# Row 0's first state built by square turns and transfers, and slot 0 reordered: the state product last, U5 behind row 1's mixing

## The chip, the cores and the metric

The kernel runs on 8 cores of one Trainium2 chip. Each core takes 2 of the 16 batch rows; nothing is exchanged between cores. The metric is the device time of one launch on the slowest core, in microseconds.

## The reference

The first layer is a normalised graph product with a residual; the second is three steps of a gated unit whose inputs are mixed by the same adjacency matrix (512 nodes, 256 features).

```python
def _lin(v, W, b):
    return einsum('...i,oi->...o', v, W) + b
h = maximum(_layernorm(x), 0)
x = x + (einsum('nm,bmd->bnd', adj, h) @ weight + bias)
h0 = h = maximum(_layernorm(x), 0)
for _ in range(3):
    a = einsum('nm,bmd->bnd', adj, h)
    av = concatenate([a, a], axis=-1)
    z = sigmoid(_lin(av, w3_w, w3_b) + _lin(h, u3_w, u3_b))
    r = sigmoid(_lin(av, w4_w, w4_b) + _lin(h, u3_w, u3_b))
    hv = tanh(_lin(av, w5_w, w5_b) + _lin(r * h, u5_w, u5_b))
    h = (1 - z) * h + z * hv
return x + h
```

## The kernel before

The three steps of the two rows are six slots, taken in turn: slot c does step c // 2 of row c % 2. Every fp32 product is three passes (high x high, low x high, high x low), so each operand is split by ScalarE (high part) and VectorE (low part) first. A slot mixes the state by the adjacency (24 products into `ps_a`), multiplies the state by U3 (into `ps_z`), the mixed rows by W4 (`ps_r`), W3 (added to `ps_z`) and W5 (`ps_v`), and r*h by U5 (added to `ps_v`), 12 products each. The mixing needs the state by nodes and the gates need it by features: each new state is turned by VectorE in 32x32 squares, and transfers from SyncE's and GpSimd's queues carry the squares to their places. The first state of row 0 is turned instead by TensorE (`turn_first`, 8 transposes between two passes of slot 0's mixing); that of row 1 by squares and transfers (`move_first`). Each engine runs its instructions in program order, and the order around slots 0 and 1 is what is rearranged below.

Of the kernel before, what the change touches and what calls it, by code (L numbers as in the profile page):

```python
# [20 lines left out]
def adjacency_blocks_kernel(nc, x, adj_t, l0_weight, l0_bias, gate_weights, u_weights, gate_biases, out):  # L21
# [14 lines left out]
    with ctx:  # L36
# [78 lines left out]
        first_moved = [sem(f"first_moved{q}") for q in range(2)]  # L115
# [16 lines left out]
        adj_done, proj_done, turned = sem("adj_done"), sem("proj_done"), sem("turned")  # L132
# [49 lines left out]
        def state_landed(engine, c):  # L182

            engine.wait_ge(near_moved[c], 16 * G * (G - 1))
            engine.wait_ge(opposite_moved[c], 16 * G)

        def move_first(engine, q):

            by_place = x2_squares[1].rearrange("p (e j n) -> p e j n", e=G, j=J)
            engine.wait_ge(first_squared, 1)  # L190
            for g in range(q * G // 2, (q + 1) * G // 2):
                for e in range(G):
                    engine.dma_start(outs[1][quadrant(e), :, tile(g)],
                                     by_place[quadrant(g), e, :, :]).then_inc(first_moved[q], 16)
# [16 lines left out]
        def _(sp):  # L211
# [20 lines left out]
            def move_state(c):  # L232
                sp.wait_ge(state_squared, c + 1)
                if c == 0:

                    sp.wait_ge(h_init, ROWS * J)
                else:

                    sp.wait_ge(nat_lo_ready, T * (4 + c))
                for e in range(G):  # L240
                    for g in (e, (e + 1) % G, (e - 1) % G):
                        sp.dma_start(landed_square(e, g), state_square(e, g)).then_inc(near_moved[c], 16)
# [10 lines left out]
            move_first(sp, 0)  # L253
# [14 lines left out]
        def _(pool):  # L268
# [29 lines left out]
            inverse_std(1, 1)  # L298
            inverse_std(2, 0)
            gate_sum(W4, 1)  # L300
            inverse_std(2, 1)
            gate_sum(W3, 0)
            gate_sum(W5, 2)

            pool.wait_ge(nat_lo_ready, T * 2 + T)
            weight_rest(pool, U3)
            weight_rest(pool, U5)
            pool.wait_ge(h_lo_ready, J)
            weight_rest(pool, W4)
            inverse_std(3, 0)  # L310
            inverse_std(3, 1)
            weight_rest(pool, W3)
# [3 lines left out]
            move_first(pool, 1)  # L316

            for c in range(BACKS):
# [7 lines left out]
                for e in range(G):  # L326
                    pool.dma_start(landed_square(e, (e + 2) % G),  # L327
                                   state_square(e, (e + 2) % G)).then_inc(opposite_moved[c], 16)

        @block.tensor  # L330
        def _(pe):
# [47 lines left out]
            def turn_first():  # L379

                pe.wait_ge(xn_ready, T * 2 + T)
                for j in range(J):
                    for t in range(T):
                        mm = pe.transpose(nodes_of(ps_z[j][:], t), xn[0][:, t, tile(j)], ident[:])  # L384
                    mm.then_inc(turned, 1)

            def slot(c):
                s = c % 2
                def state_part(j):

                    if c == 0:

                        pe.wait_ge(h_init, j + 1)
                    else:
                        pe.wait_ge(z_ready, J * (c - 1) + j + 1)
# [11 lines left out]
                if c == 0:  # L407

                    for j in range(J):
                        pe.wait_ge(a_lo_ready, j + 1)  # L410
                        for i in (HIHI, HILO):
                            if (j, i) == (0, HILO):
                                turn_first()
                            for k in range(T):
                                mix(2, 0, j, k, i, start=(i == HIHI and k == 0), stop=False)
                    for j in range(J):
                        for k in range(T):
                            mm = mix(2, 0, j, k, LOHI, start=False, stop=(k == T - 1))
                        mm.then_inc(adj_done, 1)
                order = (HIHI, LOHI, HILO) if c < ROWS else (HIHI, HILO, LOHI)  # L420
                for j in range(J if c > 0 else 0):
                    pe.wait_ge(a_lo_ready, J * (c + 1) + j + 1)
                    for i in order:
# [4 lines left out]
                if c < ROWS:  # L428
                    state_ready()
                    state_part(0)  # L430
# [3 lines left out]
                if c > 0:  # L434

                    pe.wait_ge(r_sum_ready, J * (c - 1) + J)
# [22 lines left out]
                for j in range(J if c < END else 0):  # L459
                    if c == 0:  # L460

                        pe.wait_ge(x2_ready, J + j + 1)
                    else:
                        pe.wait_ge(v_ready, J * (c - 1) + j + 1)
# [81 lines left out]
            for c in range(SLOTS):  # L546
                slot(c)

        @block.scalar
        def _(act):  # L550
# [32 lines left out]
            def first_state(s):  # L583
                for j in range(J):
                    if s == 0:
                        act.wait_ge(turned, j + 1)
                    else:
                        for moved in first_moved:
                            act.wait_ge(moved, 16 * G * G // 2)
                    act.activation(h[s][:, j, :], (ps_z[j][:], outs[1][:, j, :])[s], ACT.Relu).then_inc(h_init, 1)  # L590
# [10 lines left out]

            def slot(c):
                s = c % 2
                split_mixed(2 + c, 0)
                if c == 0:
                    split_weight(W3)
                split_mixed(2 + c, 1)
# [3 lines left out]
                if c == 0:  # L611
                    norm_second(3, 0)
                    norm_second(3, 1)
                    split_weight(W5)
                    act.wait_ge(gate_bias_ready, 1)
# [23 lines left out]
                if 0 < c < END:  # L639
                    turned_state(c - 1)  # L640
                if c < END:
# [4 lines left out]
                    if c == 0:  # L646
                        first_state(1)
# [37 lines left out]
            first_state(0)  # L685
            split_weight(W4)
            for c in range(SLOTS):
# [3 lines left out]
        def _(dve):  # L691
# [104 lines left out]

            def slot(c):
                s = c % 2
                split_mixed(2 + c, 0)
# [22 lines left out]
                if c == 0:  # L822
                    weight_rest(dve, W5)
# [7 lines left out]
                if c == 0:  # L831
                    norm_rest(3, 0)
                    norm_rest(3, 1)
# [5 lines left out]
                if 0 < c < END:  # L839
                    turned_state(c - 1)  # L840
                if c < END:
# [7 lines left out]
                    if c == 0:  # L849
                        split_state(1, 1)  # L850
# [81 lines left out]
            norm_row(2, 3)  # L932
            norm_rest(2, 0)
# [52 lines left out]
```

## Time and profile before

| what | value |
|---|---|
| device time, median of 3 runs | 148.06 us (147.97 to 148.18) |
| the profiled execution: its own time | 147.01 us |
| its span on the slowest core (all cores: 145.0 to 145.5) | 145.5 us |
| TensorE busy (PE) | 138.0 us, 95% of the span |
| VectorE busy (DVE) | 108.5 us, 75% |
| ScalarE busy (ACT) | 77.0 us, 53% |
| GpSimd busy (POOL) | 28.9 us, 20% |
| share of TensorE in the chain that ended last | 91% |
| TensorE's waits named by the trace | 1.9 us and 1.0 us, both before the first adjacency product |
| granted TensorE clock | full in all 40 slices (core means 0.992 to 1.0) |
| ScalarE, high part of a mixed half (L581), 128x512 | 596 ns |
| ScalarE, sigmoid of the reset sum (L618); tanh (L644) | 724 ns; 688 ns |
| VectorE, low part of a mixed half (L757); product with z (L844) | 687 ns; 694 ns |
| GpSimd, low part of one weight matrix (L199) | 1290 ns |
| SyncE, issue of 8 transfers of 32 KB into `outs` (from 37.75 us) | 6.12 us; 1.9 us from issue to landing |

The span is shorter than the device time, as the profile starts with the first instruction and ends with the last. TensorE has work in nearly every slice; VectorE and ScalarE have room on average, but each in its own program order. The lengths in the last five lines are means, or come from one stretch of the trace, of operations that occur again in the changed part. PE, DVE, ACT, POOL and SP are the names of the engines in the trace; a q behind them is the engine's queue of issued transfers.

### The profile page before, as it was taken

The page shows a single profiled execution, that of the slowest core. Times are in us where ns is not written, and L with a number is a line of the kernel's source. Part 1 is how long each engine was busy: PE and PEld are TensorE (multiplying, and loading weights), DVE is VectorE, ACT ScalarE, POOL GpSimd, SP SyncE. Part 2 cuts the span into 40 slices and gives each one's busy share as a digit, 9 for nine tenths or more (in the row PEclk, how much of TensorE's full clock was granted, in tenths as well). Part 3 has the DMA queues.
Part 4 walks back from the last instruction along what each step waited for, and adds up shares of the span by engine and source line. Part 5 has one row for each costly group of instructions (what it writes and reads, how often), then busy time and mean ns, then how long its engine had stood idle before and what let it go on. Part 6 is the DMA issues. An engine that isn't in the chain of part 4 may idle for free.

```text
span 145.5 us, 2541 instructions; the slowest of 8 cores (145.0 to 145.5 us)
## 1 busy us (share of the span) xinstructions
PE 138.0 (95%) x657; PEld 115.9 (80%) x657; DVE 108.5 (75%) x231; ACT 77.0 (53%) x140; POOL 28.9 (20%) x50
## 2 busy tenths in 40 slices
PE   4889999999999999999999999999999999999970
PEld 4677989888888888888888888888888888888960
DVE  1898999799997996949479685387771895446882
ACT  3395267656766644934339453396434673144550
POOL 2415209756470050000500005000050000000000
PEclk9999999999999999999999999999999999999999
DMA  4999204920040021110211102111012110030004
GB/s 100 233 265 312 104 5 53 124 41 0 27 106 20 0 74 53 53 41 0 81 54 45 38 9 70 47 54 45 0 36 76 39 52 18 0 144 0 7 0 144
DMA packets 9746, 9.36 MB, mean 64 GB/s; under 512 B 2306, under 2 KB 6916, under 8 KB 9732
## 3 DMA queue, kind: packets, MB, share of 16 engines
q1 hardware_dynamic: 8528, 7.62, 18.5%
q0 software_dynamic: 1200, 1.57, 6.0%
q8 instruction: 6, 0.10, 0.3%
q14 instruction: 8, 0.07, 0.2%
q10 hardware_dynamic: 4, 0.00, 0.0%
HBM read 4.46 MB, written 1.05 MB: 38 GB/s over the span
## 4 chain that ended last, share of the span: by engine, by line
PE 91%; DMA 4%; issue 1%; DVE 1%; SPq 1%; DVEq 0%; ACT 0%; ACTq 0%
PE ps_a L347 26%; PE ps_z L357 8%; PE ps_z L356 8%; PE ps_z L358 8%; PE ps_v L356 7%; PE ps_v L357 7%; PE ps_v L358 7%; PE ps_r L347 4%; PE ps_r L357 4%; PE ps_r L356 4%; DMA staging<-adj_t 4%; PE ps_r L358 4%; PE ps_z L371 2%; PE ps_v L371 2%; PE ps_z L384 1%
## 5 line engine op out<-in xcount | busy, mean ns | idle before, releaser
L327 POOL DMA_DIRECT2D staging<-staging x16 | 7.9, 498 | 58.5 <-DVE staging L793 58.5
L581 ACT ACTIVATE a_hi<-ps_a 128x512 fp32r<-128x512 f32 x14 | 8.3, 596 | 18.1 <-PE ps_a L347 18.1
L757 DVE TENSOR_TENSOR a_lo<-ps_a,a_hi 128x512 fp32r<-128x512 f32 x14 | 9.4, 687 | 8.9 <-ACT a_hi L581 8.9
L347 PE MATMUL ps_a<-adj_hi,nat_hi 128*128 128x512 f32 x56 | 15.6, 391 | 0.1
L347 PE MATMUL ps_a<-adj_lo,nat_hi 128*128 128x512 f32 x56 | 15.4, 391 | 0.0
L347 PE MATMUL ps_a<-adj_hi,nat_lo 128*128 128x512 f32 x56 | 15.3, 389 | 0.0
L618 ACT ACTIVATE r<-r,gate_bias 128x512 f32<-128x512 f32 x12 | 8.4, 724 | 11.8 <-DVE r L821 11.8
L821 DVE TENSOR_TENSOR r<-ps_r,hu 128x512 f32<-128x512 f32 x12 | 8.1, 687 | 8.1 <-PE ps_r L358 8.1
L844 DVE TENSOR_TENSOR v<-v,z 128x512 f32<-128x512 f32 x10 | 6.9, 694 | 8.4 <-ACT v L644 8.4
L644 ACT ACTIVATE v<-ps_v,gate_bias 128x512 f32<-128x512 f32 x10 | 6.9, 688 | 10.5 <-PE ps_v L358 10.5
L347 PEld LDWEIGHTS ps_a<-adj_hi,nat_hi 128*128 128x128 f32 x56 | 10.4, 188 | 2.5 <-issue 0.5
L347 PEld LDWEIGHTS ps_a<-adj_hi,nat_lo 128*128 128x128 f32 x56 | 10.5, 188 | 2.2
L347 PEld LDWEIGHTS ps_a<-adj_lo,nat_hi 128*128 128x128 f32 x56 | 10.4, 188 | 2.1
L358 PE MATMUL ps_z<-a_hi,w_lo 128*128 128x512 f32 (+1 forms) x28 | 10.5, 374 | 0.0
L356 PE MATMUL ps_z<-a_hi,w_hi 128*128 128x512 f32 (+1 forms) x28 | 10.5, 374 | 0.0
L357 PE MATMUL ps_z<-a_lo,w_hi 128*128 128x512 f32 (+1 forms) x28 | 10.5, 374 | 0.0
L356 PE MATMUL ps_z<-h_hi,w_hi 128*128 128x512 f32 x24 | 9.3, 389 | 0.0
L357 PE MATMUL ps_z<-h_lo,w_hi 128*128 128x512 f32 x24 | 9.3, 389 | 0.0
L358 PE MATMUL ps_z<-h_hi,w_lo 128*128 128x512 f32 x24 | 9.3, 389 | 0.0
L356 PE MATMUL ps_r<-a_hi,w_hi 128*128 128x512 f32 x24 | 9.3, 389 | 0.0
L357 PE MATMUL ps_r<-a_lo,w_hi 128*128 128x512 f32 x24 | 9.3, 389 | 0.0
L358 PE MATMUL ps_r<-a_hi,w_lo 128*128 128x512 f32 x24 | 9.3, 389 | 0.0
(117 smaller groups left out, 337.8 us busy)
## 6 DMA issues: line engine op xcount, KB each, us to landing
staging<-staging SPq DMA_DIRECT2D x48, 32.0 KB, 1.9
outs<-xs SPq DMA_DIRECT2D x40, 32.0 KB, 1.9
xs<-x SPq DMA_DIRECT2D x4, 256.0 KB, 5.3
staging<-adj_t SPq DMA_DIRECT2D x4, 256.0 KB, 6.2
w_sum<-gate_weights SPq DMA_DIRECT2D x3, 256.0 KB, 9.0
w_sum<-gate_weights POOLq DMA_DIRECT2D x3, 256.0 KB, 5.3
w_sum<-u_weights SPq DMA_DIRECT2D x2, 256.0 KB, 8.6
staging<-staging POOLq DMA_DIRECT2D x16, 32.0 KB, 1.7
```

The costliest lines, as they stand in the source:

```text
L327: pool.dma_start(landed_square(e, (e + 2) % G), state_square(e, (e + 2) % G)).then_inc(opposite_moved[c], 16)
L347: return pe.matmul(mix_bank[q][j][:], rows[s][:, k, tile(j)], columns[:, k, :], start=start, stop=stop, skip_group_check=True)
L356: pe.matmul(to, whi, hi[:, k, nodes], start=(start and k == 0), stop=False, skip_group_check=True)
L357: pe.matmul(to, whi, lo[:, k, nodes], start=False, stop=False, skip_group_check=True)
L358: mm = pe.matmul(to, wlo, hi[:, k, nodes], start=False, stop=(stop and k == J - 1), skip_group_check=True)
L371: return pe.matmul(to, rows[s][:, k, tile(t)], columns[:, W0, k, :], start=False, stop=(k == J - 1 and i == LOHI and t % HALF == HALF - 1) ...
L581: act.activation(to, sums, ACT.Copy).then_inc(a_hi_ready, 1)
L618: act.activation(r[:, j, :], r[:, j, :], ACT.Sigmoid, bias=gate_bias[:, BIAS_R, j:j + 1]).then_inc(r_ready, 1)
L644: act.activation(v[:, j, :], ps_v[j][:], ACT.Tanh, bias=gate_bias[:, BIAS_V, j:j + 1]).then_inc(v_ready, 1)
L757: dve.tensor_tensor(to, sums, high.bitcast(F32), ALU.subtract).then_inc(a_lo_ready, 1)
L821: dve.tensor_tensor(r[:, j, :], ps_r[j][:], hu[:, j, :], ALU.add).then_inc(r_sum_ready, 1)
L844: dve.tensor_tensor(v[:, j, :], v[:, j, :], z[:, j, :], ALU.mult).then_inc(zv_ready, 1)
```

## The change

Row 0's first state no longer passes through TensorE: VectorE turns row 0's normalised rows in squares (`first_squares(0)`), 16 transfers split over SyncE (9), GpSimd (4) and ScalarE (3) carry them into `outs[0]`, and ScalarE reads them there. Row 1's 16 transfers are split 8 and 8 between SyncE and GpSimd, as are those of each later state (12 and 4 before). Slot 0 has its own code: its order on TensorE is mixing, W4, W3, W5, U3 (now into `ps_a`, and kept apart from `ps_z`), then row 1's mixing, then slot 0's U5, then slot 1. VectorE adds the U3 part to z as it does to r. The order of the weight splits and of the small normalisation steps on ScalarE, VectorE and GpSimd moves with it. Declarations of semaphores are left out.

```diff
-            engine.wait_ge(near_moved[c], 16 * G * (G - 1))
-            engine.wait_ge(opposite_moved[c], 16 * G)
-        def move_first(engine, q):
-            by_place = x2_squares[1].rearrange("p (e j n) -> p e j n", e=G, j=J)
-            engine.wait_ge(first_squared, 1)
-            for g in range(q * G // 2, (q + 1) * G // 2):
-                for e in range(G):
-                    engine.dma_start(outs[1][quadrant(e), :, tile(g)],
-                                     by_place[quadrant(g), e, :, :]).then_inc(first_moved[q], 16)
+            engine.wait_ge(near_moved[c], 16 * G * G // 2)
+            engine.wait_ge(opposite_moved[c], 16 * G * G // 2)
+        first_shares = ((range(0, 9), range(12, 16), range(9, 12)), (range(0, 8), range(8, 16)))
+        def move_first(engine, s, q):
+            by_place = x2_squares[s].rearrange("p (e j n) -> p e j n", e=G, j=J)
+            engine.wait_ge(first_squared, s + 1)
+            for i in first_shares[s][q]:
+                g, e = i // G, i % G
+                engine.dma_start(outs[s][quadrant(e), :, tile(g)],
+                                 by_place[quadrant(g), e, :, :]).then_inc(first_moved[s][q], 16)
+        def first_landed(engine, s):
+            for moved, share in zip(first_moved[s], first_shares[s]):
+                engine.wait_ge(moved, 16 * len(share))
         def weight_rest(engine, w):
...
                 for e in range(G):
-                    for g in (e, (e + 1) % G, (e - 1) % G):
+                    for g in (e, (e + 1) % G):
                         sp.dma_start(landed_square(e, g), state_square(e, g)).then_inc(near_moved[c], 16)
...
-            move_first(sp, 0)
+            move_first(sp, 0, 0)
+            move_first(sp, 1, 0)
...
             inverse_std(1, 1)
+            gate_sum(W4, 1)
+            gate_sum(W3, 0)
+            weight_rest(pool, U3)
             inverse_std(2, 0)
-            gate_sum(W4, 1)
+            gate_sum(W5, 2)
             inverse_std(2, 1)
-            gate_sum(W3, 0)
-            gate_sum(W5, 2)
-            pool.wait_ge(nat_lo_ready, T * 2 + T)
-            weight_rest(pool, U3)
-            weight_rest(pool, U5)
-            pool.wait_ge(h_lo_ready, J)
+            pool.wait_ge(gate_bias_loaded, 16)
+            pool.tensor_tensor(gate_bias[:], bias_raw[:, 0], bias_raw[:, 1], ALU.add).then_inc(gate_bias_ready, 1)
+            move_first(pool, 0, 1)
             weight_rest(pool, W4)
+            weight_rest(pool, W3)
+            weight_rest(pool, W5)
             inverse_std(3, 0)
             inverse_std(3, 1)
-            weight_rest(pool, W3)
-            pool.wait_ge(gate_bias_loaded, 16)
-            pool.tensor_tensor(gate_bias[:], bias_raw[:, 0], bias_raw[:, 1], ALU.add).then_inc(gate_bias_ready, 1)
-            move_first(pool, 1)
+            weight_rest(pool, U5)
+            move_first(pool, 1, 1)
...
                 for e in range(G):
-                    pool.dma_start(landed_square(e, (e + 2) % G),
-                                   state_square(e, (e + 2) % G)).then_inc(opposite_moved[c], 16)
+                    for g in ((e + 2) % G, (e - 1) % G):
+                        pool.dma_start(landed_square(e, g), state_square(e, g)).then_inc(opposite_moved[c], 16)
...
-            def turn_first():
-                pe.wait_ge(xn_ready, T * 2 + T)
-                for j in range(J):
-                    for t in range(T):
-                        mm = pe.transpose(nodes_of(ps_z[j][:], t), xn[0][:, t, tile(j)], ident[:])
-                    mm.then_inc(turned, 1)
+            def first_slot():
+                for j in range(J):
+                    pe.wait_ge(a_lo_ready, j + 1)
+                    for i in (HIHI, HILO):
+                        for k in range(T):
+                            mix(2, 0, j, k, i, start=(i == HIHI and k == 0), stop=False)
+                for j in range(J):
+                    for k in range(T):
+                        mm = mix(2, 0, j, k, LOHI, start=False, stop=(k == T - 1))
+                    mm.then_inc(adj_done, 1)
+                for k in range(J):
+                    for parts, ready, mixed, mixed_ready in ((w_hi, w_hi_ready[W4], a_hi, a_hi_ready),
+                                                             (w_lo, w_lo_ready[W4], a_hi, a_hi_ready),
+                                                             (w_hi, w_hi_ready[W4], a_lo, a_lo_ready)):
+                        pe.wait_ge(ready, 1)
+                        pe.wait_ge(mixed_ready, J * 2 + k + 1)
+                        for j in range(J):
+                            mm = pe.matmul(ps_r[j][:], parts[:, W4, k, tile(j)], mixed[0][:, k, :],
+                                           start=(k == 0 and parts is w_hi and mixed is a_hi),
+                                           stop=(k == J - 1 and mixed is a_lo), skip_group_check=True)
+                            if k == J - 1 and mixed is a_lo:
+                                mm.then_inc(r_done, 1)
+                weights_ready(W3)
+                for j in range(J):
+                    pe.wait_ge(x2_ready, j + 1)
+                    weighted(ps_z[j], W3, j, a_hi[0], a_lo[0], True, True).then_inc(z_done, 1)
+                weights_ready(W5)
+                for j in range(J):
+                    pe.wait_ge(x2_ready, J + j + 1)
+                    weighted(ps_v[j], W5, j, a_hi[0], a_lo[0], True, False)
+                weights_ready(U3)
+                pe.wait_ge(h_hi_ready, J)
+                pe.wait_ge(h_lo_ready, J)
+                for j in range(J):
+                    weighted(ps_a[j], U3, j, h_hi[0], h_lo[0], True, True).then_inc(hu_done, 1)
+            def first_end():
+                weights_ready(U5)
+                pe.wait_ge(rh_hi_ready, J)
+                pe.wait_ge(rh_lo_ready, J)
+                for j in range(J):
+                    weighted(ps_v[j], U5, j, rh_hi, rh_lo, False, True).then_inc(v_done, 1)
             def slot(c):
                 s = c % 2
                 def state_part(j):
-                    if c == 0:
-                        pe.wait_ge(h_init, j + 1)
-                    else:
-                        pe.wait_ge(z_ready, J * (c - 1) + j + 1)
+                    pe.wait_ge(z_ready, J * (c - 1) + j + 1)
                     weighted(ps_z[j], U3, j, h_hi[s], h_lo[s], True, True).then_inc(hu_done, 1)
...
+                    if c == 1:
+                        pe.wait_ge(hu_copied, j + 1)
                     for i in order:
                         for k in range(T):
                             mm = mix(2 + c, s, j, k, i, start=(i == HIHI and k == 0),
                                      stop=(i == order[-1] and k == T - 1))
                     mm.then_inc(adj_done, 1)
                 if c < ROWS:
+                    first_end()
                     state_ready()
                     state_part(0)
                 state_part(1)
                 weights_ready(W4)
-                if c > 0:
-                    pe.wait_ge(r_sum_ready, J * (c - 1) + J)
+                pe.wait_ge(r_sum_ready, J * (c - 1) + J)
                 for k in range(J):
                     mixed_ready(2 + c, k)
...
                         mm.then_inc(proj_done, 1)
-            for c in range(SLOTS):
+            first_slot()
+            for c in range(1, SLOTS):
...
             def first_state(s):
-                for j in range(J):
-                    if s == 0:
-                        act.wait_ge(turned, j + 1)
-                    else:
-                        for moved in first_moved:
-                            act.wait_ge(moved, 16 * G * G // 2)
-                    act.activation(h[s][:, j, :], (ps_z[j][:], outs[1][:, j, :])[s], ACT.Relu).then_inc(h_init, 1)
+                first_landed(act, s)
+                for j in range(J):
+                    act.activation(h[s][:, j, :], outs[s][:, j, :], ACT.Relu).then_inc(h_init, 1)
...
+            def first_slot():
+                split_mixed(2, 0)
+                split_mixed(2, 1)
+                first_state(0)
+                norm_second(3, 0)
+                norm_second(3, 1)
+                for j in range(J):
+                    act.wait_ge(hu_done, j + 1)
+                    act.activation(hu[:, j, :], ps_a[j][:], ACT.Copy).then_inc(hu_copied, 1)
+                act.wait_ge(gate_bias_ready, 1)
+                for j in range(J):
+                    act.wait_ge(r_sum_ready, j + 1)
+                    act.activation(r[:, j, :], r[:, j, :], ACT.Sigmoid,
+                                   bias=gate_bias[:, BIAS_R, j:j + 1]).then_inc(r_ready, 1)
+                for j in range(J):
+                    act.wait_ge(rh_ready, j + 1)
+                    act.activation(rh_hi[:, j, :], r[:, j, :], ACT.Copy).then_inc(rh_hi_ready, 1)
+                def update_gate(j):
+                    act.wait_ge(z_sum_ready, j + 1)
+                    act.activation(z[:, j, :], z[:, j, :], ACT.Sigmoid,
+                                   bias=gate_bias[:, BIAS_Z, j:j + 1]).then_inc(z_ready, 1)
+                update_gate(0)
+                split_mixed(3, 0)
+                first_state(1)
+                update_gate(1)
+                split_mixed(3, 1)
+                for j in range(J):
+                    act.wait_ge(v_done, j + 1)
+                    act.activation(v[:, j, :], ps_v[j][:], ACT.Tanh,
+                                   bias=gate_bias[:, BIAS_V, j:j + 1]).then_inc(v_ready, 1)
+                for j in range(J):
+                    act.wait_ge(h_new, j + 1)
+                    act.activation(h_hi[0][:, j, :], h[0][:, j, :], ACT.Copy).then_inc(h_hi_ready, 1)
             def slot(c):
                 s = c % 2
-                split_mixed(2 + c, 0)
-                if c == 0:
-                    split_weight(W3)
-                split_mixed(2 + c, 1)
+                if c > 1:
+                    split_mixed(2 + c, 0)
+                    split_mixed(2 + c, 1)
                 for j in range(J):
                     act.wait_ge(hu_done, J * c + j + 1)
                     act.activation(hu[:, j, :], ps_z[j][:], ACT.Copy).then_inc(hu_copied, 1)
-                if c == 0:
-                    norm_second(3, 0)
-                    norm_second(3, 1)
-                    split_weight(W5)
-                    act.wait_ge(gate_bias_ready, 1)
                 for j in range(J):
                     act.wait_ge(r_sum_ready, J * c + j + 1)
                     act.activation(r[:, j, :], r[:, j, :], ACT.Sigmoid,
                     split_reset(1)
                     update_gate(0)
                 update_gate(1)
-                if 0 < c < END:
+                if c < END:
                     turned_state(c - 1)
-                if c < END:
                     for j in range(J):
                         act.wait_ge(v_done, J * c + j + 1)
                         act.activation(v[:, j, :], ps_v[j][:], ACT.Tanh,
                                        bias=gate_bias[:, BIAS_V, j:j + 1]).then_inc(v_ready, 1)
-                    if c == 0:
-                        first_state(1)
...
             norm_second(2, 1)
-            first_state(0)
             split_weight(W4)
-            for c in range(SLOTS):
+            split_weight(W3)
+            move_first(act, 0, 2)
+            split_weight(W5)
+            first_slot()
+            for c in range(1, SLOTS):
                 slot(c)
...
+            def first_squares(s):
+                dve.wait_ge(xn_ready, T * (2 + s) + T)
+                squares_of_nat(xn[s], x2_squares[s]).then_inc(first_squared, 1)
+            def first_slot():
+                def reset_sum(j):
+                    dve.wait_ge(hu_copied, j + 1)
+                    dve.wait_ge(r_done, j + 1)
+                    dve.tensor_tensor(r[:, j, :], ps_r[j][:], hu[:, j, :], ALU.add).then_inc(r_sum_ready, 1)
+                def update_sum(j):
+                    dve.wait_ge(z_done, j + 1)
+                    dve.tensor_tensor(z[:, j, :], ps_z[j][:], hu[:, j, :], ALU.add).then_inc(z_sum_ready, 1)
+                def keep_part(j):
+                    dve.wait_ge(z_ready, j + 1)
+                    dve.scalar_tensor_tensor(out=keep[:, j, :], in0=z[:, j, :], scalar=1.0, in1=h[0][:, j, :],
+                                             op0=ALU.subtract, op1=ALU.mult).then_inc(keep_ready, 1)
+                def update_product(j):
+                    dve.wait_ge(v_ready, j + 1)
+                    dve.tensor_tensor(v[:, j, :], v[:, j, :], z[:, j, :], ALU.mult).then_inc(zv_ready, 1)
+                split_mixed(2, 0)
+                split_mixed(2, 1)
+                norm_stats(3, 1)
+                for b in range(J):
+                    norm_var(3, b)
+                for b in range(J):
+                    norm_eps(3, b)
+                for b in range(J):
+                    norm_shift(3, b)
+                    for t in range(b * HALF, (b + 1) * HALF):
+                        norm_row(3, t)
+                split_state(0, 0)
+                first_squares(1)
+                norm_rest(3, 0)
+                norm_rest(3, 1)
+                reset_sum(0)
+                update_sum(0)
+                reset_sum(1)
+                for j in range(J):
+                    dve.wait_ge(r_ready, j + 1)
+                    dve.tensor_tensor(r[:, j, :], r[:, j, :], h[0][:, j, :], ALU.mult).then_inc(rh_ready, 1)
+                for j in range(J):
+                    dve.wait_ge(rh_hi_ready, j + 1)
+                    dve.tensor_tensor(rh_lo[:, j, :], r[:, j, :], rh_hi[:, j, :].bitcast(F32),
+                                      ALU.subtract).then_inc(rh_lo_ready, 1)
+                update_sum(1)
+                keep_part(0)
+                split_mixed(3, 0)
+                split_state(1, 1)
+                keep_part(1)
+                update_product(0)
+                split_mixed(3, 1)
+                update_product(1)
+                for j in range(J):
+                    dve.wait_ge(zv_ready, j + 1)
+                    dve.wait_ge(keep_ready, j + 1)
+                    dve.tensor_tensor(h[0][:, j, :], v[:, j, :], keep[:, j, :], ALU.subtract).then_inc(h_new, 1)
+                squares_of_state(0)
+                split_state(2, 0)
             def slot(c):
                 s = c % 2
-                split_mixed(2 + c, 0)
+                if c > 1:
+                    split_mixed(2 + c, 0)
                 if c == END:
...
                                           ALU.add).then_inc(out_ready, 1)
-                split_mixed(2 + c, 1)
-                if 0 < c <= ROWS:
+                if c > 1:
+                    split_mixed(2 + c, 1)
+                if c <= ROWS:
                     dve.wait_ge(x2_ready, J * (c - 1) + J)
...
                     squares_of_nat(x2[c - 1], x2_squares[c - 1]).then_inc(x2_squared, 1)
-                if c == 0:
-                    for b in range(J):
-                        norm_shift(3, b)
-                        for t in range(b * HALF, (b + 1) * HALF):
-                            norm_row(3, t)
-                    dve.wait_ge(xn_ready, T * 3 + T)
-                    squares_of_nat(xn[1], x2_squares[1]).then_inc(first_squared, 1)
                 for j in range(J):
                     dve.wait_ge(hu_copied, J * c + j + 1)
                     dve.wait_ge(r_done, J * c + j + 1)
                     dve.tensor_tensor(r[:, j, :], ps_r[j][:], hu[:, j, :], ALU.add).then_inc(r_sum_ready, 1)
-                if c == 0:
-                    weight_rest(dve, W5)
                 for j in range(J):
                     dve.wait_ge(r_ready, J * c + j + 1)
...
                     dve.wait_ge(z_ready, J * c + j + 1)
                     dve.scalar_tensor_tensor(out=keep[:, j, :], in0=z[:, j, :], scalar=1.0, in1=h[s][:, j, :],
                                              op0=ALU.subtract, op1=ALU.mult).then_inc(keep_ready, 1)
-                if 0 < c < END:
+                if c < END:
                     turned_state(c - 1)
-                if c < END:
                     for j in range(J):
                         dve.wait_ge(v_ready, J * c + j + 1)
...
-                    if c == 0:
-                        split_state(1, 1)
                     if c < BACKS:
...
             norm_row(2, 3)
+            first_squares(0)
             norm_rest(2, 0)
             norm_rest(2, 1)
             residual(1, 0)
             residual(1, 1)
-            split_state(0, 0)
             norm_stats(3, 0)
-            norm_stats(3, 1)
-            norm_var(3, 0)
-            norm_var(3, 1)
-            norm_eps(3, 0)
-            norm_eps(3, 1)
-            for c in range(SLOTS):
+            first_slot()
+            for c in range(1, SLOTS):
                 slot(c)
...
```

## Rows read from the trace of the kernel before

**Rows 1.** Chain of waits, slots 0 and 1: start us, us, engine, tile, line.

```profile
26.36 0.87 PE ps_z L384 x8
...
61.74 0.23 PE ps_v L356
```

**Rows 2.** Timeline, ScalarE, row 1's first state: start us, us, operation, shapes, count.

```profile
46.10 1.14 ACT L590 ACTIVATE h<-outs 128x512 f32<-128x512 f32 x2
...
47.15 1.14 ACT L593 ACTIVATE h_hi<-h 128x512 fp32r<-128x512 f32 x2
```

**Rows 3.** Timeline, VectorE, end of slot 0 and slot 1.

```profile
49.33 1.30 DVE L793 STREAM_TRANSPOSE staging<-h 128x512 f32<-128x512 f32 x2
...
52.92 1.42 DVE L782 STREAM_TRANSPOSE xs<-x 128x256 f32<-128x256 f32 x4
...
55.73 1.37 DVE L821 TENSOR_TENSOR r<-ps_r,hu 128x512 f32<-128x512 f32 x2 [1.40 <-PE ps_r L358]
...
58.87 1.36 DVE L829 TENSOR_TENSOR rh_lo<-r,rh_hi 128x512 fp32r<-128x512 f32 x2 [0.16 <-ACT rh_hi L623]
```

More of the change, by code:

```diff
@@ L114, in adjacency_blocks_kernel @@
         first_squared = sem("first_squared")
-        first_moved = [sem(f"first_moved{q}") for q in range(2)]
+        first_moved = [[sem(f"first_moved{s}_{q}") for q in ("sp", "pool", "act")[:3 - s]] for s in range(ROWS)]
+        z_sum_ready = sem("z_sum_ready")
         x2_squared, x2_moved = sem("x2_squared"), [sem(f"x2_moved{s}") for s in range(ROWS)]
@@ L130, in adjacency_blocks_kernel @@
             sem(k) for k in ("bias_cleared", "two_rows_ready", "bias_high_ready", "bias_parts_ready"))
-        adj_done, proj_done, turned = sem("adj_done"), sem("proj_done"), sem("turned")
+        adj_done, proj_done = sem("adj_done"), sem("proj_done")
         hu_done, r_done, z_done, v_done = (sem(f"{k}_done") for k in ("hu", "r", "z", "v"))
@@ L406, in slot @@
                     state_part(0)
-                if c == 0:
-                    for j in range(J):
[L410 to L415, printed above, removed]
-                    for j in range(J):
-                        for k in range(T):
-                            mm = mix(2, 0, j, k, LOHI, start=False, stop=(k == T - 1))
-                        mm.then_inc(adj_done, 1)
                 order = (HIHI, LOHI, HILO) if c < ROWS else (HIHI, HILO, LOHI)
-                for j in range(J if c > 0 else 0):
+                for j in range(J):
                     pe.wait_ge(a_lo_ready, J * (c + 1) + j + 1)
+                    if c == 1:
+                        pe.wait_ge(hu_copied, j + 1)
                     for i in order:
@@ L459, in slot @@
                 for j in range(J if c < END else 0):
-                    if c == 0:
-                        pe.wait_ge(x2_ready, J + j + 1)
-                    else:
-                        pe.wait_ge(v_ready, J * (c - 1) + j + 1)
+                    pe.wait_ge(v_ready, J * (c - 1) + j + 1)
                     weighted(ps_v[j], W5, j, a_hi[s], a_lo[s], True, False)
@@ L583, in first_state @@
             def first_state(s):
+                first_landed(act, s)
                 for j in range(J):
-                    if s == 0:
-                        act.wait_ge(turned, j + 1)
-                    else:
-                        for moved in first_moved:
-                            act.wait_ge(moved, 16 * G * G // 2)
-                    act.activation(h[s][:, j, :], (ps_z[j][:], outs[1][:, j, :])[s], ACT.Relu).then_inc(h_init, 1)
+                    act.activation(h[s][:, j, :], outs[s][:, j, :], ACT.Relu).then_inc(h_init, 1)
                 for j in range(J):
@@ L821, in slot @@
                     dve.tensor_tensor(r[:, j, :], ps_r[j][:], hu[:, j, :], ALU.add).then_inc(r_sum_ready, 1)
-                if c == 0:
-                    weight_rest(dve, W5)
                 for j in range(J):
@@ L830, in slot @@
                                       ALU.subtract).then_inc(rh_lo_ready, 1)
-                if c == 0:
-                    norm_rest(3, 0)
-                    norm_rest(3, 1)
                 for j in range(J):
@@ L848, in slot @@
                         dve.tensor_tensor(h[s][:, j, :], v[:, j, :], keep[:, j, :], ALU.subtract).then_inc(h_new, 1)
-                    if c == 0:
-                        split_state(1, 1)
                     if c < BACKS:
```

## The prediction

> TensorE bounds this kernel: from its first adjacency product to the last gate its chain has no gap, so the change can gain only by removing TensorE work, and loses by whatever wait it opens. It removes row 0's eight turns, 0.87 us [rows 1]; every other product stays. With no wait, slot 1's U5 product would start at 61.74 - 0.87 = 60.9 us [rows 1].
>
> The new waits. At the start of slot 0 I find none over 0.1 us: the high split of the first mixed half, 0.60 us, just fits beside the other half's last four products. Slot 0's state product and row 1's mixing find their operands about 1 us early. Behind them slot 0's end comes late. Its U5 now stands behind row 1's mixing, and its tanh stands, on ScalarE, behind row 1's first state. Row 1's squares, turned near 39.3 us, need about 6.1 us of issues and land near 46.7 us. The two relus and two high copies take 2.3 us [rows 2], then one gate, one mixed split and the tanh 1.9 us: 50.9 us. VectorE follows with five operations of 0.69 us (two products, a mixed rest, two new states), the state's squares 1.30, its low part 1.3 and the squares of x2 1.42, all in program order ahead of slot 1's reset sum [rows 3]: 58.4 us. From that sum to the end of the last low part of r*h took 4.5 us (55.73 to 60.23) [rows 3]. So U5 can start near 62.9 us rather than 60.9: TensorE waits 2.0 us. Before, those squares were done by 54.34 us and VectorE waited 1.40 us for TensorE; that slack is used up.
>
> Sum: 148.06 - 0.87 + 2.0 = 149.2 us. Later slots keep their order, so the loss should neither grow nor be won back.
>
> The strongest way to the other side: VectorE's run after the tanh is 2 us shorter or starts 2 us sooner than I count, U5 finds its operands, and only the removed turns show: 147.2 us.
>
> I predict 149.2 us, range 147.9 to 150.0; chances: faster 0.18, within 0.2% 0.09, slower 0.73.

## The result, and the profile after

The changed kernel takes 149.12 us (median of 22 runs) where the kernel before took 147.56 us in the same comparison: the ratio is 1.0088, with a 95% interval of 1.0067 to 1.0109. That is 1.3 us slower (0.0088 x 147.56). The medians here include runs that the ratio leaves out, because the cores of one die were disturbed in them; the ratio is the number to go by. The profiled execution took 148.73 us and its span is 147.2 us, 1.7 us more than before.

The busy times of TensorE, VectorE and ScalarE look almost as before; GpSimd, which has more transfers to issue, went from 28.9 to 40.5 us (the page of the changed kernel: busy us, share of the span, instructions):

```profile
PE 137.8 (94%) x649; PEld 114.2 (78%) x649; DVE 110.2 (75%) x236; ACT 76.8 (52%) x140; POOL 40.5 (28%) x71
```

The chain that ended last, in shares of the span by engine, tells more: TensorE had 91% of it before, and now it passes through VectorE, ScalarE and the transfers (the same page).

```profile
PE 60%; DVE 11%; SPq 7%; issue 6%; ACT 5%; DMA 5%; POOL 1%; DVEq 1%; ACTq 0%; POOLq 0%
```

The list of waits has two lines that the kernel before did not have, both on TensorE (engine, tile, line, releaser: us in total, times, longest):

```profile
PE ps_z L366 <- DVE h_lo L828: 1.0, 1, 1.0
...
PE ps_v L366 <- DVE rh_lo L947: 0.8, 1, 0.8
```

The first is slot 1's U3 product, which waits for the low part of row 1's first state. The second is slot 1's U5 product, which waits for the low part of r*h. In the timeline of the changed kernel they stand here (start us, us, operation, idle time before it and its releaser):

```profile
51.29 0.47 PE L366 MATMUL ps_z<-h_hi,w_hi 128*128 128x512 f32 x1 [1.03 <-DVE h_lo L828]
...
63.23 0.47 PE L366 MATMUL ps_v<-rh_hi,w_hi 128*128 128x512 f32 x1 [0.81 <-DVE rh_lo L947]
```

To see what each wait costs, I cut TensorE's time into four stretches by the starts of four products that every version has, read on each core's timeline: A from slot 0's first mixing product to row 1's, B from there to slot 1's U3 (slot 0's U5 is in B where it stands behind row 1's mixing), C from there to slot 1's U5, D from there to the end of the last product. Medians of the 8 cores, us:

| kernel | A | B | C | D | all |
|---|---|---|---|---|---|
| before | 20.00 | 5.44 | 10.88 | 79.35 | 115.68 |
| changed | 16.57 | 9.17 | 11.93 | 79.45 | 117.15 |

One product every 0.227 us (24 in 5.44 us) makes the stretches comparable. A had 84 products and the eight turns: 20.00 - 84 x 0.2267 = 0.96 us for the turns. It now has 72 products, 16.32 us, so 0.25 us are lost: at the start of W4, whose first product starts at 30.90 us, right behind the high split of its operand (it ends at 30.76 us), and in the wider gaps behind it. B has 36 products, 8.16 us: 1.01 us are lost. C has the 48 products of before: 1.05 us are lost. D loses 0.10 us. The account is -0.96 + 0.25 + 1.01 + 1.05 + 0.10 = +1.45 us, against 1.47 us in the table. What lies ahead of A is not in it: the first mixing product starts at 25.12 us before and at 25.35 us after (medians of the cores, which lie between 25.04 and 25.58 us).

ScalarE's timeline of the changed kernel, from slot 0's first update gate to its tanh; the relu of row 1's first state answers to [rows 2]:

```profile
46.24 0.71 ACT L652 ACTIVATE z<-z,gate_bias 128x512 f32<-128x512 f32 x1
...
46.86 0.58 ACT L614 ACTIVATE a_hi<-ps_a 128x512 fp32r<-128x512 f32 x1
...
47.97 1.15 ACT L619 ACTIVATE h<-outs 128x512 f32<-128x512 f32 x2 [0.54 <-DMA outs<-xs]
...
49.03 1.14 ACT L622 ACTIVATE h_hi<-h 128x512 fp32r<-128x512 f32 x2
...
50.07 0.70 ACT L652 ACTIVATE z<-z,gate_bias 128x512 f32<-128x512 f32 x1
50.68 0.57 ACT L614 ACTIVATE a_hi<-ps_a 128x512 fp32r<-128x512 f32 x1
...
51.16 1.25 ACT L662 ACTIVATE v<-ps_v,gate_bias 128x512 f32<-128x512 f32 x2
```

VectorE's, from the first product behind that tanh to the low parts of r*h in slot 1; the last four lines answer to [rows 3]:

```profile
51.93 0.69 DVE L880 TENSOR_TENSOR v<-v,z 128x512 f32<-128x512 f32 x1 [0.29 <-ACT v L662]
52.54 0.68 DVE L817 TENSOR_TENSOR a_lo<-ps_a,a_hi 128x512 fp32r<-128x512 f32 x1
53.15 0.68 DVE L880 TENSOR_TENSOR v<-v,z 128x512 f32<-128x512 f32 x1
53.74 1.29 DVE L918 TENSOR_TENSOR h<-v,keep 128x512 f32<-128x512 f32 x2
54.95 1.30 DVE L853 STREAM_TRANSPOSE staging<-h 128x512 f32<-128x512 f32 x2
56.17 1.25 DVE L828 TENSOR_TENSOR h_lo<-h,h_hi 128x512 fp32r<-128x512 f32 x2
...
57.34 1.42 DVE L842 STREAM_TRANSPOSE xs<-x 128x256 f32<-128x256 f32 x4
58.67 1.25 DVE L941 TENSOR_TENSOR r<-ps_r,hu 128x512 f32<-128x512 f32 x2
...
60.25 1.31 DVE L944 TENSOR_TENSOR r<-r,h 128x512 f32<-128x512 f32 x2 [0.32 <-ACT r L678]
...
61.77 1.31 DVE L947 TENSOR_TENSOR rh_lo<-r,rh_hi 128x512 fp32r<-128x512 f32 x2 [0.21 <-ACT rh_hi L683]
```

From 51.93 us to the reset sum at 58.67 us VectorE has no gap at all. Before, it waited 1.40 us for TensorE ahead of the same sum [rows 3]; now the sum's operands have been there for over a microsecond when VectorE comes to it.

### The profile page after: what moved, and what is told of

Its sections match the earlier page's. It is cut to its first block, busy times and chain, and to the rows that moved or that the text cites. A ratio compares the mean times of both kernels' runs of the same rounds, so it can differ in the third digit from the quotient of the medians.

```text
span 147.2 us, 2555 instructions; the slowest of 8 cores (146.4 to 147.2 us)
## 1 busy us (share of the span) xinstructions
PE 137.8 (94%) x649; PEld 114.2 (78%) x649; DVE 110.2 (75%) x236; ACT 76.8 (52%) x140; POOL 40.5 (28%) x71
## 3 DMA queue, kind: packets, MB, share of 16 engines
q0 software_dynamic: 1840, 2.23, 7.3%
HBM read 4.46 MB, written 1.05 MB: 37 GB/s over the span
## 4 chain that ended last, share of the span: by engine, by line
PE 60%; DVE 11%; SPq 7%; issue 6%; ACT 5%; DMA 5%; POOL 1%; DVEq 1%; ACTq 0%; POOLq 0%
PE ps_a L357 18%; SPq L197 7%; PE ps_z L366 6%; PE ps_z L367 6%; PE ps_z L368 6%; PE ps_v L366 5%; PE ps_v L368 5%; PE ps_v L367 5%; PE ps_r L368 3%; PE ps_r L367 3%; PE ps_r L366 3%; DMA outs<-xs 3%; DVE xs L842 2%; DMA bias_row<-l_bias 2%; DVE a_lo L817 1%
## 5 line engine op out<-in xcount | busy, mean ns | idle before, releaser
L338 POOL DMA_DIRECT2D staging<-staging x32 | 15.7, 498 | 52.5 <-DVE staging L853 52.5
L678 ACT ACTIVATE r<-r,gate_bias 128x512 f32<-128x512 f32 x10 | 7.0, 724 | 11.7 <-DVE r L941 11.7
L941 DVE TENSOR_TENSOR r<-ps_r,hu 128x512 f32<-128x512 f32 x10 | 6.7, 686 | 6.7 <-PE ps_r L368 6.7
L366 PE MATMUL ps_v<-rh_hi,w_hi 128*128 128x512 f32 (+1 forms) x24 | 9.0, 376 | 0.8 <-DVE rh_lo L947 0.8
L703 ACT ACTIVATE v<-ps_v,gate_bias 128x512 f32<-128x512 f32 x8 | 5.5, 689 | 7.1 <-PE ps_v L368 7.1
L208 POOL TENSOR_TENSOR w_lo<-w_sum,w_hi 128x512 fp32r<-128x512 f32 x6 | 8.0, 1366 | 3.5 <-ACT w_hi L593 3.5
L367 PE MATMUL ps_v<-rh_lo,w_hi 128*128 128x512 f32 (+1 forms) x24 | 8.9, 372 | 0.0
L368 PE MATMUL ps_v<-rh_hi,w_lo 128*128 128x512 f32 (+1 forms) x24 | 8.9, 372 | 0.0
L368 PE MATMUL ps_v<-a_hi,w_lo 128*128 128x512 f32 (+1 forms) x24 | 8.9, 372 | 0.0
L367 PE MATMUL ps_v<-a_lo,w_hi 128*128 128x512 f32 (+1 forms) x24 | 8.9, 372 | 0.0
```

The lines of the kernel that those rows point to most:

```text
L208: engine.tensor_tensor(w_lo[:, w], w_sum[:, w], w_hi[:, w].bitcast(F32), ALU.subtract).then_inc(w_lo_ready[w], 1)
L338: pool.dma_start(landed_square(e, g), state_square(e, g)).then_inc(opposite_moved[c], 16)
L366: pe.matmul(to, whi, hi[:, k, nodes], start=(start and k == 0), stop=False, skip_group_check=True)
L367: pe.matmul(to, whi, lo[:, k, nodes], start=False, stop=False, skip_group_check=True)
L368: mm = pe.matmul(to, wlo, hi[:, k, nodes], start=False, stop=(stop and k == J - 1), skip_group_check=True)
L678: act.activation(r[:, j, :], r[:, j, :], ACT.Sigmoid, bias=gate_bias[:, BIAS_R, j:j + 1]).then_inc(r_ready, 1)
```

## The experiments

Two theories were to be told apart. Theory A: slot 1's U5 hangs on ScalarE's and VectorE's program order, from slot 0's tanh on. Theory B: the transfers of row 1's first state land too late, the chain of waits runs through them, and both waits follow from that. For all kernels below but the one with the turns on TensorE, the interval of the ratio overlaps the changed kernel's (1.0067 to 1.0109), so they are compared by the stretches: over the cores of one kernel A, C and D vary by 0.1 us at most, while B varies by up to 0.8 us with the landing of row 1's transfers.

### The squares of x2 later (x2_squares_later)

```diff
 # VectorE, slot(c)
-                if c <= ROWS:
+                if c == ROWS:
                     dve.wait_ge(x2_ready, J * (c - 1) + J)
                     squares_of_nat(x2[c - 1], x2_squares[c - 1]).then_inc(x2_squared, 1)
...
                     dve.tensor_tensor(rh_lo[:, j, :], r[:, j, :], rh_hi[:, j, :].bitcast(F32),
                                       ALU.subtract).then_inc(rh_lo_ready, 1)
+                if c == 1:
+                    dve.wait_ge(x2_ready, J)
+                    squares_of_nat(x2[0], x2_squares[0]).then_inc(x2_squared, 1)
```

> The changed kernel, with VectorE's squares of x2 for row 0 (1.42 us) moved in slot 1 from ahead of the reset sums to behind the low parts of r*h; nothing is left out. Theory A (VectorE's run in program order behind slot 0's tanh ends too late for slot 1's U5): the 0.81 us of idle time before that U5, about 1.06 us of lost issue time, goes, while the 1.03 us wait for row 1's low parts at slot 1's U3 stays; the time falls by about 1.0 us against the changed kernel, to about 1.002 of the kernel before. Theory B (the late landing of row 1's first state costs the time, and the wait at U5 only follows from it): under 0.3 us gained, ratio near 1.008.

Measured: ratio to the kernel before 1.0048 (1.0001 to 1.0095). The stretches are A 16.58, B 9.45, C 11.00, D 79.35, all 116.35 us: C gives back 0.93 us, while B is 0.28 us longer than in the changed kernel. TensorE's line for U5 is gone from the waits, and its U5 product has no idle time before it (this kernel's waits and timeline, core 2):

```profile
PE ps_z L366 <- DVE h_lo L828: 1.1, 1, 1.1
```

```profile
61.99 0.39 PE L366 MATMUL ps_v<-rh_hi,w_hi 128*128 128x512 f32 x1
```

The wait at U5 goes by moving one VectorE operation of 1.42 us, though row 1's state lands no earlier. That is what theory A expects of U5. The gain is 0.80 us in the stretches (117.15 - 116.35) and not 1.0 us, as the wait at U3 is a little longer in this run, and once U5's wait is gone the one at U3 counts.

### The shares of row 1's transfers, 7 and 9 (row1_shares_7_9)

```diff
-        first_shares = ((range(0, 9), range(12, 16), range(9, 12)), (range(0, 8), range(8, 16)))
+        first_shares = ((range(0, 9), range(12, 16), range(9, 12)), (range(0, 7), range(7, 16)))
```

> The changed kernel, with row 1's 16 first transfers split 7 to SyncE and 9 to GpSimd instead of 8 and 8, so that the last lands about 0.8 us earlier. Theory A: ScalarE, busy until 47.44 us with the gate and the mixed split ahead of row 1's relu, can start only 0.53 us sooner; both waits shift with it and the time falls by about 0.5 us, ratio about 1.005. Theory B (the landing is the cause): the relu and all behind it start 0.8 us or more sooner, and the time falls by 0.8 to 1.2 us, ratio 1.001 to 1.003.

Measured: ratio 1.0102 (1.0036 to 1.0168); A 16.59, B 9.24, C 11.93, D 79.45, all 117.20 us. No gain in the medians, and both waits are there. The edit did not do what it was made for. On core 6 SyncE issued its last transfer at 45.13 us, 0.83 us sooner than in the changed kernel (45.96 us), but it took 2.66 us to land instead of 1.87, so it landed at 47.8 us in both (this kernel's chain of waits):

```profile
43.06 2.03 SPq L197
...
45.13 2.66 DMA outs<-xs
```

On six cores stretch B is 9.14 to 9.50 us, where the changed kernel's cores have 8.93 to 9.41. On the other two, cores 4 and 5, the transfers land before ScalarE is free, the relu waits for none of them, B is 8.72 us and the whole 116.72 and 116.70 us. Both waits are there on these two as well, at U3 shorter, at U5 unchanged (timeline, core 5, TensorE):

```profile
50.81 0.47 PE L366 MATMUL ps_z<-h_hi,w_hi 128*128 128x512 f32 x1 [0.38 <-DVE h_lo L828]
...
62.74 0.47 PE L366 MATMUL ps_v<-rh_hi,w_hi 128*128 128x512 f32 x1 [0.81 <-DVE rh_lo L947]
```

So the medians tell nothing between the theories, but these two cores speak for theory A: the landing is out of the way and the kernel gains 0.45 us, not 0.8 to 1.2.

### Both edits, and the low parts of row 0's new state later (later_squares_7_9)

```diff
 # VectorE, end of first_slot
                 squares_of_state(0)
-                split_state(2, 0)
...
 # VectorE, slot(c), behind the low parts of r*h
+                if c == 1:
+                    split_state(2, 0)
+                    dve.wait_ge(x2_ready, J)
+                    squares_of_nat(x2[0], x2_squares[0]).then_inc(x2_squared, 1)
```

> Both edits together, and the low parts of row 0's new state (1.25 us of VectorE) also moved behind the low parts of r*h in slot 1. Theory A: no wait at slot 1's U5 at all, with about 1.5 us to spare; at slot 1's U3 about 0.5 us of idle time stays; the time falls by 1.06 + 0.53 = 1.6 us against the changed kernel, ratio 0.998 of the kernel before. If the three lost stretches (0.25, 1.2 and 1.06 us) were not what made up the difference, the time stays above the kernel before.

Measured: ratio 1.0036 (1.0003 to 1.0068); A 16.60, B 9.11, C 10.98, D 79.35, all 116.06 us. The low parts of r*h end at 60.82 us, far ahead of TensorE, and VectorE waits for TensorE again ahead of the reset sum, as it did before the change (timeline of this kernel, core 7, VectorE):

```profile
54.84 1.29 DVE L853 STREAM_TRANSPOSE staging<-h 128x512 f32<-128x512 f32 x2
56.32 1.37 DVE L940 TENSOR_TENSOR r<-ps_r,hu 128x512 f32<-128x512 f32 x2 [0.18 <-PE ps_r L368]
57.93 1.38 DVE L943 TENSOR_TENSOR r<-r,h 128x512 f32<-128x512 f32 x2 [0.24 <-ACT r L678]
59.45 1.37 DVE L946 TENSOR_TENSOR rh_lo<-r,rh_hi 128x512 fp32r<-128x512 f32 x2
```

The stretches fall by 1.09 us (117.15 - 116.06) and not by the 1.6 us expected: the new shares brought nothing, so the wait at U3 stayed (B loses 0.95 us). The kernel stays 0.38 us of the stretches above the one before. No kernel was run with both waits gone.

### The new order with the turns on TensorE (turns_on_tensore)

```diff
 # TensorE, first_slot
                     for i in (HIHI, HILO):
+                        if (j, i) == (0, HILO):
+                            turn_first()
...
-                    pe.wait_ge(x2_ready, j + 1)
+                    pe.wait_ge(h_init, j + 1)
                     weighted(ps_z[j], W3, j, a_hi[0], a_lo[0], True, True).then_inc(z_done, 1)
 # the queues and VectorE
-            move_first(sp, 0, 0)
-            move_first(pool, 0, 1)
-            move_first(act, 0, 2)
-            first_squares(0)
...
 # ScalarE, first_state: row 0 waits for the turns and reads ps_z, row 1 reads outs[1] as before
```

> The changed kernel's new order alone: row 0's first state turned by TensorE as before (8 transposes in slot 0's mixing), with no squares and no transfers for row 0; W3 waits for the relu that reads ps_z. Theory A: everything behind shifts by the 0.87 us of the turns, since each later wait hangs on TensorE's own progress through the U3 product; the time rises by 0.7 to 0.9 us over the changed kernel, ratio about 1.014. Rival C (row 0's squares and transfers themselves hold up VectorE, GpSimd or the queues, so that moving the turns off TensorE gains little): the time stays within 0.3 us of the changed kernel, ratio near 1.009.

Measured: ratio 1.0193 (1.0128 to 1.0259); A 17.46, B 9.41, C 11.93, D 79.46, all 118.28 us. A grows by 0.89 us, about the turns' own length (0.87 us in the kernel before), and both waits stay. The whole grows by 1.13 us, more than the 0.7 to 0.9 us expected: the other 0.24 us lie in B, ahead of the U3 that waits for row 1's state, and were not followed. So the removed turns do come back as time, and no stretch gets shorter without row 0's squares and transfers, so they hold nothing up: rival C falls. The reorder without the removal costs 118.28 - 115.68 = 2.6 us.

### Half of row 1's transfers (half_row1_transfers)

```diff
-        first_shares = ((range(0, 9), range(12, 16), range(9, 12)), (range(0, 8), range(8, 16)))
+        first_shares = ((range(0, 9), range(12, 16), range(9, 12)), (range(0, 4), range(8, 12)))
...
+            pool.memset(outs[1][:], 0.0).then_inc(cleared, 1)
+            pool.wait_ge(cleared, 1)
```

> The changed kernel with only 8 of row 1's 16 first transfers (4 on SyncE, 4 on GpSimd), so that half of row 1's first state is zeros from an early memset on GpSimd; every operation keeps its place and size. Theory A (ScalarE's and VectorE's program order behind slot 0's reset gate sets the time, the landing adds little): the relu starts as soon as ScalarE has the high part of the first mixed half, near 47.4 us instead of 47.9; TensorE's wait at slot 1's U3 falls from 1.0 to about 0.5 us, that at slot 1's U5 stays 0.8 us; from slot 0's mixing to slot 1's U5 about 0.5 us less than the changed kernel's 37.7, ratio about 1.005 of the kernel before. Theory B (the landing of the transfers causes both waits): both go, 2 us less, ratio 0.995.

This kernel leaves out eight of row 1's sixteen transfers, and that half of its first state is zeros. Measured: ratio 1.0050 (1.0031 to 1.0069); A 16.58, B 8.74, C 11.94, D 79.44, all 116.70 us. The relu no longer waits for any transfer, as it stands right behind the high part of the mixed half, yet both waits of TensorE remain (timeline of this kernel, core 2, ScalarE and then TensorE):

```profile
46.63 0.58 ACT L616 ACTIVATE a_hi<-ps_a 128x512 fp32r<-128x512 f32 x1
47.10 1.14 ACT L621 ACTIVATE h<-outs 128x512 f32<-128x512 f32 x2
```

```profile
50.41 0.47 PE L368 MATMUL ps_z<-h_hi,w_hi 128*128 128x512 f32 x1 [0.37 <-DVE h_lo L830]
...
62.35 0.47 PE L368 MATMUL ps_v<-rh_hi,w_hi 128*128 128x512 f32 x1 [0.80 <-DVE rh_lo L949]
```

The landing is worth 0.45 us (117.15 - 116.70), and not the 2 us of theory B. All eight cores lie within 0.08 us here.

### The same, with row 1's first state ahead of the gate (half_transfers_state_first)

```diff
 # ScalarE, first_slot
-                update_gate(0)
-                split_mixed(3, 0)
                 first_state(1)
+                update_gate(0)
+                split_mixed(3, 0)
                 update_gate(1)
 # VectorE, first_slot
-                keep_part(0)
-                split_mixed(3, 0)
                 split_state(1, 1)
+                keep_part(0)
+                split_mixed(3, 0)
                 keep_part(1)
```

> The kernel with half of row 1's transfers, and in addition row 1's first state (relu, high and low parts) ahead of slot 0's first update gate and of the first mixed split, on ScalarE and on VectorE; the same work in another order. Theory A (slot 1's U5 hangs on the run behind slot 0's tanh, which this order doesn't start sooner): TensorE's wait at slot 1's U3 goes wholly, and the wait at its U5 grows by the same 0.4 to 0.5 us, to about 1.3 us; the time stays within 0.1 us of the kernel with half of the transfers. Rival (the two waits add up, each with a cause of its own): the time falls by a further 0.5 us, ratio about 1.002.

Measured: ratio 1.0066 (1.0035 to 1.0096), not to be told from the 1.0050 of the kernel above; A 16.57, B 8.18, C 12.47, D 79.47, all 116.70 us. The wait at U3 is gone (B is 8.18 us, and its 36 products need 8.16), the idle time before U5 has grown from 0.80 to 1.12 us, a gap has opened ahead of slot 1's W3 (0.43 us from the start of the product before it, where 0.23 is usual), and the sum is the same to 0.01 us (timeline, core 2, TensorE):

```profile
55.43 0.39 PE L370 MATMUL ps_r<-a_hi,w_lo 128*128 128x512 f32 x1
55.86 0.47 PE L368 MATMUL ps_z<-a_hi,w_hi 128*128 128x512 f32 x1
...
62.70 0.47 PE L368 MATMUL ps_v<-rh_hi,w_hi 128*128 128x512 f32 x1 [1.12 <-DVE rh_lo L949]
```

W3 adds to the bank from which ScalarE first copies the U3 part, so the kernel lets it wait for that copy, which ScalarE makes behind slot 0's tanh and the high part of row 0's new state. This is the run that separates the two waits. Taking 0.56 us out of B adds 0.53 us to C: slot 1's U5 starts when VectorE has finished its run, whatever TensorE does before it.

## Why the prediction was right, and which step of it was not

**The main cause of the outcome.** The kernel is 1.3 us slower (ratio 1.0088, 1.0067 to 1.0109) because slot 1's U5 product can't start before ScalarE and VectorE have worked off what the new order puts between slot 0's late tanh and slot 1's low parts of r*h. TensorE loses 1.01 us ahead of slot 1's U3 and 1.05 us ahead of slot 1's U5, 0.35 us in small gaps elsewhere, and the removed turns give back 0.96 us. Shown by runs: with the squares of x2, 1.42 us of VectorE, moved behind the low parts of r*h, the stretch from slot 1's U3 to its U5 falls from 11.93 to 11.00 us, against 10.88 before the change. With half of row 1's transfers left out the two waits remain (0.37 and 0.80 us of idle time), and the time from the first mixing to the last product falls only from 117.15 to 116.70 us. And with row 1's first state then also moved ahead of slot 0's gate, the wait at U3 goes, the stretch up to U5 grows by the same half microsecond, and the time stays at 116.70 us. Two things are read from the trace and shown by no run: that the tanh is late because of what stands ahead of it on ScalarE, and what the kernel would take with both waits gone.

**The removed turns, forecast as 0.87 us saved: right.** The stretch that held them, from slot 0's first mixing product to row 1's, gave 0.96 us by the count of products, and with the turns put back alone into the new order the same stretch grew from 16.57 to 17.46 us, 0.89 us.

**Nothing lost at the start of slot 0, forecast as no wait over 0.1 us: slightly low.** The stretch lost 0.25 us, at the start of W4 and behind it. **The operands of slot 0's state product and of row 1's mixing in time: right.** Neither has a wait in the trace.

**The landing of row 1's first state, forecast near 46.7 us: 1.1 us early.** The last transfer was issued at 45.96 us and landed 1.87 us later; the relu began at 47.97 us. I had taken 6.1 us for eight issues from one core of the kernel before, whose eight cores show 5.84 to 6.74 us; here they took 6.71 us, begun 0.5 us later than I had put them. ScalarE was also later than counted, busy until 47.44 us: with the landing out of the way the relu began only half a microsecond sooner.

**The wait at slot 1's U3, put at nothing: wrong.** This is the step that failed. The prediction counted row 1's first state only as time on ScalarE ahead of the tanh, and never asked when slot 1's U3 reads it; it put all 2.0 us of TensorE's waiting at U5. In the changed kernel the low part of that state was 1.03 us late for U3. The relu's lateness explains it: TensorE was ready for U3 at 50.1 us and the low part ended at 51.0 us; with the relu 1.3 us sooner, at the forecast time, the low part would have ended near 49.8 us (an estimate). But ScalarE was not free before 47.44 us, and with the landing out of the way U3 still waited 0.37 us. That the sum came out all the same is partly luck: this wait lies ahead of a product that would have waited anyway, and what U3 waited, U5 did not wait again.

**VectorE's run, forecast 7.5 us from the tanh (50.9 us) to the reset sum (58.4 us), and U5 near 62.9 us: the right place, by two errors that cancel.** The first half of the tanh ended 1.0 us later than counted. The run behind it took 6.7 us (51.93 to 58.67) and not 7.5 us: operations in a row start every 0.60 us though each shows 0.69 us busy, as one's end overlaps the next one's start. From the reset sum to the end of the low parts it took 4.4 us, where 4.5 was taken from the kernel before. U5 started at 63.23 us. So the path is right, and that its end was off by only 0.3 us is luck.

**The sum, forecast +1.1 us: measured +1.3 us**, with the interval from 1.0 to 1.6 us (0.67% to 1.09% of 147.56 us), and +1.47 us in the stretches of the profiled executions. Of the 0.3 us by which the stretches exceed the forecast, 0.25 us lie at the start of slot 0 and 0.10 us in the last stretch.

**Nothing won back or lost later: right.** The 79.35 us from slot 1's U5 to the last product became 79.45 us, and were 79.35 us again in both kernels whose U5 did not wait. So the new split of the later states' transfers between the two queues cost nothing there.

**The way to the other side, U5 finding its operands (147.2 us): half there.** Moving 2.67 us of VectorE's work out of the run, with nothing left out and row 1's transfers split 7 and 9, did make U5 find them, and the kernel still stayed at 1.0036 (1.0003 to 1.0068) of the kernel before: with U5 on time, the wait at U3 counts, with 0.95 us lost there.

## What to carry to other kernels

Where an engine is full from end to end, a change that removes its work is judged by what its other order does to the engines in its shadow: follow each from its last late input, in program order, to the next product that needs it, and compare with the slack that it had (here 1.40 us of VectorE's waiting, all used up). When a list of waits shows two in a row on the bound engine, they need not add up: the later product may start at a time set elsewhere, and then removing the first wait only lengthens the second. To learn which, take the first away and see whether the later start moves.

The Trainium skill, page "Perfetto Trace Analysis", section "Optimization Strategies", says to optimize the engines that block the critical path when the matmul engine is idle. Here the trace agrees for VectorE (0.93 us back ahead of U5 by moving one operation); but the chain of waits also led through the transfers, which were worth 0.45 us.

## What the runs showed of the hardware that had not been expected

Eight issues in a row on SyncE's queue are not eight equal ones. Five took 0.60 us, the sixth took 2.23 us, and the next ones 0.60 us again (chain of waits of the changed kernel, core 6, the end of row 1's transfers: start us, us, what):

```profile
43.05 2.23 SPq L197
45.28 0.04 issue
45.32 0.60 SPq L197
45.92 0.04 issue
45.96 1.87 DMA outs<-xs
```

In the changed kernel the sixth was the long one on six cores (1.97 to 2.23 us) and the seventh on the other two (1.53 and 1.25 us). The kernel before has it too, the sixth on all eight cores (1.10 to 2.19 us), so a length for eight issues read on one core does not hold for the others.

With four issues none was long, but the last transfer was: in the kernel with half of row 1's transfers the last of GpSimd's four took 4.00 us from issue to landing (chain of waits, core 2):

```profile
41.71 4.00 DMA outs<-xs
```

With seven issues on SyncE the last took 2.66 us to land, with eight 1.87 us, where the page has a median of 1.9 us for the 49 issues of this kind. So the time lost in such a series shows now in an issue and now in a landing, and issuing one transfer fewer did not bring the last landing forward. Why is open. The Trainium skill, page "DMA: Bandwidth & Descriptors", section "Anatomy of one DMA", gives about 2.0 us as the fixed part of a transfer issued from GpSimd; GpSimd's median here is near it, with 1.8 us to landing for 32 KB, but the single transfer above took twice that.
